# Graph 1's gathers released by the sums 20 chunks back in place of 24

## The edit

Each pair of gathers waits for four more chunks to have been summed. The rows that it overwrites, the gathers, their order and all other waits stay as they are.

```diff
                     if i >= 3 and k % 2 == 0:
-                        g.wait_ge(p_sum, sums_in((i - 3) * CG + k + 2))
+                        g.wait_ge(p_sum, sums_in((i - 3) * CG + k + 6))
                     g.indirect_dma_start(out=G1[i % 3][:, k, :], out_offset=None, in_=g1.table,
                                          in_offset=bass.IndirectOffsetOnAxis(ap=g1.idx[:, c:c + 1], axis=0)).then_inc(l_g[i % 3], 16)
```

## The program it belongs to

```python
edge_index = jnp.stack([src, dst])                     # graph 1: 100000 edges, 6250 nodes, sorted by dst
x = x + _L0_gnn_ref(_layernorm(x, axis=-1), ...)       # graph attention, 8 heads of 32
x = x + _L0_ffn_ref(_layernorm(x, axis=-1)[None], ...) # router on graph 2 (131072 edges), 4 experts
# inside _L0_gnn_ref
alpha = jax.nn.leaky_relu(a_src[src] + a_dst[dst], NEG_SLOPE)
ex = jnp.exp(alpha - amax[dst])
msg = h[src] * attn[:, :, None]
out = jax.ops.segment_sum(msg, dst, num_segments=N)
```

## Baseline

| what | value |
|---|---|
| median of three runs | 2469.84 us (2466.17 to 2473.15) |
| profiled execution, its own time | 2471.2 us |
| its span | 2469.4 us |
| TensorE busy | 2055.4 us, 83% |
| VectorE busy | 1918.2 us, 78% |
| GpSimd busy | 1646.8 us, 67% |
| graph 1's gathers on GpSimd | 832, from 136.4 to 1323.5 us |
| VectorE's idle time at `score` until gathers landed | 5.6 us, 3 times |

### One profiled run, no edit

The page is one execution under the profiler, slowest core; times in us unless marked ns, Lnnn a source line. Parts: engine busy times, 40 slices in busy tenths (PEclk is TensorE's granted clock), DMA queues, the critical chain, the costliest instruction groups (busy, mean ns, idle before and its releaser), DMA issues.

```text
span 2469.4 us, 38960 instructions
## 1 busy us (share of the span) xinstructions
PE 2055.4 (83%) x10732; PEld 1308.4 (53%) x10816; DVE 1918.2 (78%) x5403; ACT 859.0 (35%) x2046; POOL 1646.8 (67%) x1778
## 2 busy tenths in 40 slices
PE   0867877689999989999976777999999899899816
PEld 0634444455655555556554455665656555555515
DVE  7688999899999999999986983565655555555557
ACT  6531111123333323333312654444434344343313
POOL 0456777777777767777775545777777777777700
PEclk9987998899999989999988786999999999999958
DMA  5343444444444444444447001223222322222259
GB/s 165 106 127 110 124 126 119 127 123 121 119 121 117 122 111 115 116 121 117 121 115 195 3 7 34 75 80 88 69 73 69 84 69 69 72 69 69 61 187 347
DMA packets 159492, 263.19 MB, mean 107 GB/s; under 512 B 42246, under 2 KB 81988, under 8 KB 159268
## 3 DMA queue, kind: packets, MB, share of 16 engines
q0 software_dynamic: 61376, 124.22, 20.9%
q1 hardware_dynamic: 97892, 136.33, 16.9%
HBM read 219.59 MB, written 40.84 MB: 105 GB/s over the span
## 4 chain that ended last, share of the span: by engine, by line
PE 49%; DVE 22%; issue 14%; POOL 10%; DVEq 2%; DMA 2%; ACT 1%; SPq 0%; ACTq 0%; POOLq 0%
PE pb L1301 10%; PE pb L1204 8%; PE pb L1218 8%; PE pb L1189 7%; PE pb L1317 3%; POOL tab L679 3%; POOL early L679 3%; POOL dl L679 3%; DVE x_sb L2285 2%; PE pb L1190 2%; DVE big L1574 2%; PE pb L1181 2%; PE pb L1096 2%; DVE x_sb L2194 1%; DVE Gb L1610 1%
## 5 line engine op out<-in xcount | busy, mean ns | idle before, releaser
L745 POOL DMA_INDIRECT Gb<-table,idx x560 | 604.5, 1080 | 227.3 <-issue 156.3
L1218 PE MATMUL pb<-Gb,early 128*128 128x256 f32 x1568 | 394.1, 395 | 50.7 <-DVE idx L2357 50.6
L1204 PE MATMUL pb<-big,Gb 128*128 128x512 f32 (+1 forms) x832 | 413.4, 612 | 9.9 <-DVE acc L1732 8.7
L2285 DVE TENSOR_SCALAR x_sb<-iota,x_sb 128x610 bf16<-128x610 f16 x1024 | 408.4, 441 | 0.0
L1301 PE MATMUL pb<-Gb,Sall 128*128 128x264 f32 x1120 | 373.1, 432 | 41.3 <-DVE big L1574 41.0
L1218 PEld LDWEIGHTS pb<-Gb,early 128*128 128x128 f32 x1568 | 287.9, 193 | 138.3 <-DVE idx L2357 67.2
L745 POOL DMA_INDIRECT early<-table,idx x272 | 288.6, 1061 | 88.3 <-issue 75.9
L1189 PE MATMUL pb<-x_sb 128*128 128x512 bf16 x940 | 323.7, 380 | 3.2 <-DVE x_sb L2285 1.8
L823 ACT ACTIVATE x_sb<-pb 128x512 f16<-128x512 f32 x256 | 152.8, 597 | 399.7 <-PE pb L1181 399.7
L679 POOL DMA_INDIRECT dl<-table,idx x224 | 220.1, 983 | 88.1 <-issue 84.5
L833 ACT ACTIVATE early<-pb,b1c 128x512 f32<-128x512 f32 (+1 forms) x208 | 137.7, 662 | 398.1 <-PE pb L1204 397.5
(11 more groups left out here) (455 smaller groups left out, 3380.8 us busy)
## 6 DMA issues: line engine op xcount, KB each, us to landing
Sall<-dlT SPq DMA_DIRECT2D x186, 256.0 KB, 3.4
Y<-idx SPq DMA_DIRECT2D x96, 256.0 KB
big<-Y SPq DMA_DIRECT2D x16, 1024.0 KB, 11.1
x_sb<-in_x_dram SPq DMA_DIRECT2D x8, 1536.0 KB, 15.5
Gb<-table,idx POOLq DMA_INDIRECT x560
early<-table,idx POOLq DMA_INDIRECT x480
out_dram<-x_sb SPq DMA_DIRECT2D x24, 256.0 KB
Gb<-in_L_ffn_W_dram SPq DMA_DIRECT2D x8, 512.0 KB, 6.8
```

Source lines behind the costliest of these rows:

```text
L745: g.indirect_dma_start(out=G1[i % 3][:, k, :], out_offset=None, in_=g1.table, in_offset=bass.IndirectOffsetOnAxis(ap=g1.idx[:, c:c + 1], a ...
L1204: t = pe.matmul(pbank[b][:, 0:nt * 128], W1s[:, w, k, f * 128:f * 128 + 128], xT[:, t0:t0 + nt, k * 128:k * 128 + 128], start=k == 0, stop ...
L1218: t = pe.matmul(pbank[b][:, 0:D], hh[:, bi % 2, f, j * 128:j * 128 + 128], W2s[:, w, f, :], start=f == 0, stop=f == 3)
L2285: v.tensor_scalar(Bv[j % NB], iota16[:, 0:HW], winF[:, k:k + 1], bE[:, k:k + 1], ALU.is_equal, ALU.mult).then_inc(v_bv, 1)
```

## Forecast, written ahead of the run

TensorE and VectorE together were taken to bound graph 1's edge stage, GpSimd and gather landing its end. No loss in the body, some 5 us plus 1 us at the end: 2469.8 + 6 = 2476 us, between 2466 and 2497 us.

## Measured

The edit hardly moved the run time (+0.36%).

The kernel after took 2477.55 us (median of 9 runs, 2473.94 to 2480.76) against 2469.61 us before (10 runs). The ratio is 1.0036, 95% interval 1.0026 to 1.0046: slower by 7.9 us.

What follows compares the result with a forecast made beforehand.

Steps and rivals of the forecast that it cites:

- The 6 us: End of graph 1's edge stage: some 5 us for the later start plus 1 us, added to 2469.8 us.
- the sum: Whole kernel: 2469.8 + 6 = 2476 us, with loss only at the end of graph 1's edge stage.
- no loss in the body of the stage: Graph 1's edge stage before its end: gathers starting about 5 us later still land before their score, costing nothing.
- some 3 us of slack left: Body of the stage: 9.4 us from releasing sum to score, less 6.2 us for two gathers and landing.
- the one round that I had read in mid-stage: Sum of k=3 ending about 840.0 us, next round's score at 849.4 us: 9.4 us for a group's last pair.
- a start 5 us later is paid almost whole: End of graph 1's edge stage: GpSimd and landing set the pace, so the later start costs some 5 us.
- 1 us more: End of the stage: 1 us added where 2.8 + 6.9 us leave no room within a round of about 10 us.
- the pause at the end: GpSimd waits 4.67 us for a sum, resumes at 1276.27 us and issues its last 36 gathers nearly without pause.

## Looking back

### Why the prediction was nearly right, and where its terms were off

**The main cause.** Call the time from the end of a group's last gather instruction on GpSimd to the score that reads the group its lead, and the time until the rows are there the landing. With the later release each gather starts some 5 us (four gathers) later against the score that reads it, so the lead is 5 us shorter. The score pays only where less lead is left than a landing takes, and that is so at two places: at group 6, after a stall of TensorE (with the later release for groups 3 to 9 alone the kernel took 2.3 us more), and at groups 101 to 103 (for groups 92 to 103 alone, 6.0 us more). For the 82 groups between them it cost nothing that shows, 2469.75 us against 2469.78 us. At the end the greater part comes with the load of x, beside which gathers land in 6.9 to 9.6 us in place of 2: with the load held back until the last score, the later release lengthened the last three groups by 2.8 us in place of 8.0 us (5.9 to 8.0 us over repeated traces). TensorE's granted clock isn't the cause: over those three groups it was 0.76 where they took 29.03 us (old release, load held back) and 0.89 where they took 31.85 us (new release, load held back).

**Forecast: 6 us slower, 2476 us; measured 7.9 us slower, 2477.55 us.** The direction and the size hold. The 6 us were all put at the end of the stage, where 6.0 us were measured; the other 2 us come from the first groups, which the sum didn't have.

**The forecast of no loss in the body of the stage, with some 3 us of slack left.** Right as to the time, and right as to the slack for a usual round only. The lead of group 61's last gather fell from 11.4 to 6.3 us, and a landing takes 1.8 to 3.1 us where x isn't loading. No score waits from group 8 to group 100, and the time from the score of group 10 to that of group 100 is 1021.36 us before and 1021.88 us after. Up to 1 us may be lost there, by the interval of the kernel with the later release in those 82 groups alone: over all seven traces the rounds from group 10 to group 90 take 908.8 to 909.4 us with the old release and 909.9 to 910.7 us with the later one. And groups 31 to 35 were left with leads of 1.9 to 2.9 us, from 7.4 to 8.9 us before. There the slack is as good as used up, and the one round that I had read in mid-stage doesn't show it.

The Trainium skill ("DMA: Bandwidth & Descriptors", section "Anatomy of one DMA — SWDGE (gpsimd) path") gives a DMA issued by GpSimd about 2.0 us fixed plus its bytes over 436 GB/s, which makes an estimate of 2.3 us for the 135 KB of a gather. The 1.8 to 3.1 us of this case, counted from the end of GpSimd's instruction, lie around it; the 6.9 to 9.6 us beside the load don't.

**The forecast that at the end a start 5 us later is paid almost whole, and 1 us more.** Right in time: 6.0 us were measured for the last groups alone. That it is exact is luck, the interval being 3.7 to 9.4 us; and the 1 us had little ground, since two gathers and a landing, 2.8 and 6.9 us, still fit a round of 10 us. The reason was right as far as it went. The last three scores waited already before, 5.6 us in sum, so no lead was left that a later start could use up first. What it didn't tell apart is why none was left. By issue alone the price would have been 2.8 us, since the old release kept some lead: with the old release and the load held back no score waits at all, with leads of 4.1 to 4.7 us against landings of about 2 us. It was the load that had eaten this lead, and it cost the last three groups 2.4 us under the old release and 7.6 us under the new one. The later release spends this lead, and then the later start and the slower landing both show.

That the load slows the gathers is shown by holding it back; that they queue for the same DMA engines is the likely way and wasn't tested apart. The engines' busy share is 0.97 in the stretch from 1304 to 1333 us, where it was 0.43 in mid-stage and 0.50 at the end of the stage with the load held back. Each of the four transfers of x lands 28.1 us after its issue beside the gathers and 12.8 us after it when held back (medians, new release):

```profile
1304.00:1333.00 29.00, 17.41 (x76) 11.52 (x75) 16.31 (x40) 2.79 (x5) 20.96 (x22) 0.76 0.97 252
```

(The stretch from 1304 to 1333 us of the kernel after: length, busy time of PE, PEld, DVE, ACT and POOL, granted clock, DMA share, GB/s.)

The Trainium skill ("DMA: Bandwidth & Descriptors", section "Queues, rings and completion order") says that each DMA engine takes turns between the queues that have work, a packet at a time; both transfers slowing the other agrees with that, and no run here shows the turns themselves.

**What the sum left out: the first groups.** I took the round of mid-stage, 9.4 us from the sum that releases a group's last pair to the next score, for every round. Behind the stall the round from group 5 to 6 takes 7.0 us, and the kernel before had a lead of 5.4 us there (233.43 - 228.04), enough for one landing of 3.1 us and 2.3 us over, but not for four more gathers at 1.25 us. In the kernel after the score of group 6 waited 3.26 us. The stretch from the score of group 5 to that of group 7 took 17.06 us before, 20.66 us after, and 20.45 us with the later release in the first groups alone. A pause of 7.06 us of GpSimd at a sum marks the place in the trace of before; I had looked only for the pause at the end. The pause is a hint and not the test: ahead of group 3 GpSimd's pause grew from 5.06 to 10.55 us and no score waited, since groups 3 and 4 had leads of 12.9 and 12.3 us before and kept 7.4 and 4.6 us.

**Open.** The size of the loss at the first groups is known roughly: 2.3 us in the median, with an interval of 0.5 to 4.9 us. From the score of group 5 to that of group 8 four traces with the old release there show 28.15, 28.15, 29.40 and 29.40 us, and three with the later one 31.46, 31.48 and 32.75 us, so 2.1 to 4.6 us. The round from group 7 to group 8 comes in two lengths under either release (11.09 or 12.33 us under the old one, 11.03 to 12.09 us under the new), so the release isn't the cause of that, and no run tells what is. The trace after shows 12.8 us more in the stage and the medians 7.9 us more in the whole; how the stage's time differs from one execution to the next isn't known, as each kernel has one trace.

### What to carry to other kernels

Before a prefetch is released later, look at its lead in the rounds that are unlike the others: behind a stall, when the consumers catch up, and at the end, where the rounds are shorter (8 to 10 us here in place of 11). Lead that an average round doesn't use is what those rounds live on. A landing time read from a quiet stretch does not hold beside a bulk load (about 2 us against 7 to 9 us here); ask for each round what else is loading.

### What the runs showed of the hardware

A gather of 128 rows of 1056 bytes landed 1.8 to 3.1 us after GpSimd's instruction had ended, and 6.9 to 9.6 us after it when 6 MB of x were being loaded through another queue (15 waits at scores, five traces). When the load of x was held back until the gathers were done, each of its four transfers landed 12.9 us after its issue in the median in place of 26.3 us, and the kernel with the old release was then faster (0.9986, 0.9976 to 0.9995) although it started to load about 30 us later:

```profile
x_sb<-in_x_dram SPq DMA_DIRECT2D x4, 1536.0 KB, 12.9
```

(The DMA issues of that kernel, median us from issue to landing in the last column.) The load was issued from 1328.57 us on, and between 1329 and 1339 us the DMA engines moved 309 GB/s, about half of its 6.3 MB. So it went on beside the next stage, which reads x part by part, from 1340.29 us on; no instruction of ScalarE, which reads it, is shown waiting for a DMA up to 1400 us.
